# Copying the transposes of q1 as 32-bit words in a quantised feed-forward kernel

### Which function is being tuned?

```python
def act_quant(x):
    scale = 127.0 / jnp.clip(jnp.max(jnp.abs(x), axis=-1, keepdims=True), 1e-05)
    return jnp.clip(jnp.round(x * scale), -128.0, 127.0) / scale
def weight_quant(w):
    scale = 1.0 / jnp.clip(jnp.mean(jnp.abs(w)), 1e-05)
    return jnp.clip(jnp.round(w * scale), -1.0, 1.0) / scale
def bitlinear(x, w, b):
    return jnp.einsum('bsd,fd->bsf', act_quant(rmsnorm(x)), weight_quant(w)) + b
y = x + up(relu(down(x)))                      # per batch: weights scaled by the condition
h = gelu(bitlinear(y, w1, b1))                 # D = 256 -> F = 1024
out = x_in + bitlinear(h, w2, b2)              # F = 1024 -> D = 256, x_in (2, 1024, 256)
```

### Which lines change?

`q1t` keeps its 1536: ScalarE copies 256 words for each partition where it copied 512 halves. A new matmul group, `sum_w1`, picks the column sums of `w1q` into row 9 of each half of a PSUM tile (`pick` is zero but for its tenth column), and VectorE adds that tile to `b1f`, whose tenth row was zero. The tenth row of `inv` is set to -1536 once, so that the bias matmuls (10 rows where they had 9) take 1536 times the column sum off. The lists of calls on all engines are in other orders, shown below for the start and the end.

```diff
+        q1t_words = q1t_ps.bitcast(F32)
...
-        B1_ROWS = 32 + PARTS
+        B1_ROWS = 32 + PARTS + 1
         def half_rows(n):
-            return slice(32 * n, 32 * n + PARTS)
+            return slice(32 * n, 32 * n + PARTS + 1)
...
+                if n == 2:                              # down(n)
+                    pe.wait_ge(w1s_ready, 1)
...
                 if j == 0:                              # add_bias(j, s)
-                    pe.wait_ge(b1_rest, 2)
+                    pe.wait_ge(w1s_ready, 1)
...
+            def sum_w1():
+                pe.wait_ge(pick_set, 1)
+                for n in range(F // HALF):
+                    for c in range(DK):
+                        pe.wait_ge(w1_ready[0 if c == 0 else 1 + n], 1)
+                        mm = pe.matmul(q2t_words[1][32 * n:32 * n + 32, :], pick[:, :], w1q[:, c, HALF * n:HALF * (n + 1)],
+                                       start=(c == 0), stop=(c == DK - 1))
+                mm.then_inc(w1_summed, 1)
...
-                a.activation(q1t[:, k % 2].rearrange("p s k t -> p (s k t)"), q1t_ps, ACT.Copy, bias=-OFFSET)\
+                a.activation(q1t[:, k % 2].rearrange("p s k t -> p (s k t)").bitcast(F32), q1t_words, ACT.Copy)\
                     .then_inc(q1t_ready, 1)
...
+            def add_w1_sums():
+                v.wait_ge(w1_summed, 1)
+                v.wait_ge(b1_rest, 2)
+                v.tensor_tensor(b1f[0:B1_ROWS, :], q2t_words[1][0:B1_ROWS, :], b1f[0:B1_ROWS, :], ALU.add)\
+                    .then_inc(w1s_ready, 1)
...
+            p.memset(pick[:], 0.0).then_inc(zero_set, 1)
...
+            for n in range(2):
+                p.memset(inv[:, :, :, 32 * n + PARTS:32 * n + PARTS + 1], -OFFSET)
+            p.memset(pick[:, PARTS:PARTS + 1], 1.0).then_inc(pick_set, 1)
```

More of the change, by code:

```diff
@@ L63, in adaln_ffn @@
         w2s = sb("w2s", [P, D], F16)
+        pick = sb("pick", [P, 32], F16)
         b1f = sb("b1f", [P, HALF])
@@ L152, in adaln_ffn @@
         w2s_summed, w2s_ready, b1_rest = sem("w2s_summed"), sem("w2s_ready"), sem("b1_rest")
+        pick_set, w1_summed, w1s_ready = sem("pick_set"), sem("w1_summed"), sem("w1s_ready")
         up_done, y_ready, xb_ready = sem("up_done"), sem("y_ready"), sem("xb_ready")
@@ L366, in _ @@
             up(0)
+            keep_busy(6)
+            weight_sum(0)
+            transpose_q1(0)
             keep_busy(3)
-            weight_sum(0)
             down(1)
-            transpose_q1(0)
             up(1)
+            sum_w1()
             first_layer(0, 0)
+            weight_sum(1)
             transpose_inv(0)
@@ L376, in _ @@
             down(2)
+            add_bias(0, 1)
             transpose_q1(1)
-            add_bias(0, 1)
             up(2)
-            weight_sum(1)
+            down(3)
             first_layer(1, 0)
+            transpose_inv(1)
+            up(3)
+            add_bias(1, 0)
             first_layer(1, 1)
-            transpose_inv(1)
-            down(3)
-            add_bias(1, 0)
             add_bias(1, 1)
             transpose_q2(0, 0)
-            up(3)
+            up(4)
             transpose_q1(2)
             sum_w2()
-            up(4)
+            transpose_q2(0, 1)
+            first_layer(2, 0)
             transpose_inv(2)
-            first_layer(2, 0)
-            transpose_q2(0, 1)
+            first_layer(2, 1)
             add_bias(2, 0)
-            first_layer(2, 1)
+            second_layer(0, 0)
+            second_layer(0, 1)
+            add_bias(2, 1)
             transpose_q2(1, 0)
-            add_bias(2, 1)
-            second_layer(0, 1)
+            up(5)
             transpose_q1(3)
-            up(5)
-            second_layer(0, 0)
+            second_layer(1, 0)
             transpose_q2(1, 1)
+            first_layer(3, 0)
             transpose_inv(3)
[L405 to L408, removed]
             second_layer(1, 1)
@@ L411, in _ @@
             down(4)
+            add_bias(3, 0)
+            first_layer(3, 1)
+            transpose_q1(4)
             add_bias(3, 1)
+            second_layer(2, 0)
             transpose_q2(2, 1)
[L414 to L417, removed]
             transpose_inv(4)
             first_layer(4, 0)
+            first_layer(4, 1)
             transpose_q2(3, 0)
             add_bias(4, 0)
-            first_layer(4, 1)
-            up(7)
+            second_layer(2, 1)
+            up(6)
             transpose_q1(5)
@@ L426, in _ @@
             transpose_q2(3, 1)
-            second_layer(3, 0)
             transpose_inv(5)
+            up(7)
             first_layer(5, 0)
             first_layer(5, 1)
+            second_layer(3, 1)
+            add_bias(5, 1)
             add_bias(5, 0)
-            second_layer(3, 1)
             transpose_q2(4, 0)
-            add_bias(5, 1)
+            second_layer(3, 0)
             transpose_q2(4, 1)
@@ L438, in _ @@
             transpose_inv(6)
+            second_layer(4, 1)
             first_layer(6, 0)
-            second_layer(4, 1)
+            transpose_q2(5, 0)
             add_bias(6, 0)
-            transpose_q2(5, 0)
             first_layer(6, 1)
+            add_bias(6, 1)
             transpose_q2(5, 1)
             transpose_q1(7)
-            add_bias(6, 1)
+            second_layer(5, 0)
+            first_layer(7, 0)
+            transpose_inv(7)
             second_layer(5, 1)
-            transpose_inv(7)
-            first_layer(7, 0)
             add_bias(7, 0)
@@ L452, in _ @@
             add_bias(7, 1)
-            second_layer(5, 0)
             transpose_q2(6, 0)
@@ L456, in _ @@
             second_layer(6, 0)
-            transpose_q2(7, 0)
             second_layer(6, 1)
             transpose_q2(7, 1)
+            transpose_q2(7, 0)
+            second_layer(7, 1)
             second_layer(7, 0)
-            second_layer(7, 1)
         @block.scalar
@@ L466, in _ @@
             for n in range(2):
-                a.dma_start(b1f[half_rows(n), :], b1_rows[:, HALF * n:HALF * (n + 1)]).then_inc(b1_in, 16)
+                a.dma_start(b1f[32 * n:32 * n + PARTS, :], b1_rows[:, HALF * n:HALF * (n + 1)]).then_inc(b1_in, 16)
             a.preload_act_table(ACT.Gelu)
@@ L562, in _ @@
             square_y(0)
+            copy_q1t(0)
             round_w1()
@@ L566, in _ @@
             abs_sum_w2()
-            copy_q1t(0)
             copy_invt(0)
@@ L573, in _ @@
             copy_q1t(1)
+            round_w2()
+            relu(3)
             square_y(2)
-            round_w2()
             copy_invt(1)
+            square_g(0, 1)
+            gelu(1, 0)
             lower_w2()
-            gelu(1, 0)
             copy_q2t(0, 0)
-            relu(3)
-            square_g(0, 1)
+            gelu(1, 1)
             copy_q1t(2)
-            gelu(1, 1)
+            square_y(3)
             square_g(0, 0)
             copy_invt(2)
-            square_y(3)
             copy_q2t(0, 1)
             gelu(2, 0)
+            square_g(1, 1)
+            square_y(4)
             copy_q2t(1, 0)
+            square_g(1, 0)
+            copy_q1t(3)
             gelu(2, 1)
-            square_y(4)
-            copy_q1t(3)
-            square_g(1, 1)
+            copy_q2t(1, 1)
             copy_invt(3)
-            square_g(1, 0)
-            copy_q2t(1, 1)
             square_g(2, 1)
-            gelu(3, 0)
-            square_g(2, 0)
+            square_y(5)
             copy_q2t(2, 0)
             relu(4)
-            square_y(5)
+            gelu(3, 0)
+            copy_q1t(4)
+            gelu(3, 1)
+            square_g(2, 0)
             copy_q2t(2, 1)
-            gelu(3, 1)
-            copy_q1t(4)
+            copy_invt(4)
             square_g(3, 1)
-            copy_invt(4)
-            square_g(3, 0)
             copy_q2t(3, 0)
             gelu(4, 0)
-            square_y(6)
+            square_g(3, 0)
             copy_q1t(5)
@@ L616, in _ @@
             square_g(4, 0)
-            square_g(4, 1)
+            square_y(6)
+            square_y(7)
             gelu(5, 0)
             copy_q2t(4, 0)
+            square_g(4, 1)
+            copy_q2t(4, 1)
+            copy_q1t(6)
             gelu(5, 1)
-            copy_q1t(6)
-            copy_q2t(4, 1)
-            square_y(7)
             copy_invt(6)
             square_g(5, 0)
+            square_g(5, 1)
+            copy_q2t(5, 0)
             gelu(6, 0)
-            copy_q2t(5, 0)
+            gelu(6, 1)
+            copy_q1t(7)
             copy_q2t(5, 1)
-            copy_q1t(7)
-            gelu(6, 1)
+            square_g(6, 0)
             copy_invt(7)
-            square_g(5, 1)
+            square_g(6, 1)
             gelu(7, 0)
             gelu(7, 1)
-            square_g(6, 0)
             copy_q2t(6, 0)
-            square_g(6, 1)
             copy_q2t(6, 1)
@@ L640, in _ @@
             quantise_last()
+            copy_q2t(7, 1)
             copy_q2t(7, 0)
-            copy_q2t(7, 1)
         @block.vector
@@ L857, in _ @@
             round_w1(2)
```

(100 more changed lines are left out.)

### Where does the old version spend its time?

One profiled execution on the slowest core, in us unless ns is written; L12 is line 12 of the kernel. 1 busy time (PEld: TensorE's weight loads), 2 busy tenths in 40 slices (PEclk: granted clock), 3 DMA queues, 4 the chain that ended last, 5 costly groups with the idle time before them and its releaser, 6 DMA issues.

```text
span 82.1 us, 1680 instructions
## 1 busy us (share of the span) xinstructions
PE 69.9 (85%) x501; PEld 40.2 (49%) x501; DVE 70.8 (86%) x153; ACT 65.1 (79%) x127; POOL 44.6 (54%) x113
## 2 busy tenths in 40 slices
PE   3999619998895799899999999999999999947740
PEld 1444116133450355376485784574666662846730
DVE  2148779899899999999999999989999989999950
ACT  0601198839759999999999999999999899999600
POOL 6810007865679989582087382088505763974130
PEclk9999995699999999999999999999999999999999
DMA  1888999999200000000030300300030030002033
GB/s 18 288 234 270 413 419 445 413 427 389 85 0 4 8 4 0 4 0 0 0 136 0 128 0 0 128 0 8 0 128 0 0 128 0 4 37 99 0 128 128
DMA packets 3212, 9.18 MB, mean 112 GB/s; under 512 B 370, under 2 KB 882, under 8 KB 2820
## 3 DMA queue, kind: packets, MB, share of 16 engines
q1 hardware_dynamic: 3168, 9.05, 29.2%
q10 hardware_dynamic: 36, 0.04, 0.1%
HBM read 6.98 MB, written 2.10 MB: 111 GB/s over the span
## 4 chain that ended last, share of the span: by engine, by line
DVE 26%; ACT 25%; issue 14%; PE 10%; DMA 10%; POOL 7%; SPq 3%; DVEq 1%; POOLq 0%; ACTq 0%
DMA w<-w_t 10%; ACT g L512 9%; ACT junk L520 7%; DVE mx L649 7%; DVE q L690 6%; ACT junk_y L530 5%; PE q2t_ps L333 3%; DVE step L658 3%; PE h L309 2%; PE out_ps L347 2%; POOL rms L1023 2%; ACT q2t L547 2%; DVE mx L654 2%; DVE y L737 2%; PE up_ps L279 1%
## 5 line engine op out<-in xcount | busy, mean ns | idle before, releaser
L649 DVE TENSOR_REDUCE mx<-g 128x1 f32<-128x1024 f32 x16 | 19.4, 1211 | 0.5 <-ACT g L512 0.3
L512 ACT ACTIVATE g<-h,deq 128x1024 f32<-128x1024 f32 x16 | 18.1, 1136 | 0.0
L520 ACT ACTIVATE junk<-g,sq_scale 128x1024 bf16<-128x1024 f32 x15 | 17.5, 1173 | 0.0
L309 PE MATMUL h<-w1q,q1t 128*128 128x512 f16 x64 | 15.9, 380 | 0.3 <-ACT q1t L536 0.3
L347 PE MATMUL out_ps<-w2q,q2t 128*128 128x256 f16 x112 | 14.4, 273 | 0.0
L1008 POOL TENSOR_TENSOR var<-ms,eps_w 128x2 f32<-128x2 f32 (+1 forms) x10 | 2.7, 266 | 19.2 <-ACT junk_y L530 10.8
L690 DVE TENSOR_SCALAR q<-g,m 128x1024 f32<-128x1024 f32 (+1 forms) x16 | 12.0, 756 | 0.1
L347 PEld LDWEIGHTS out_ps<-w2q,q2t 128*128 128x128 f16 x112 | 11.0, 98 | 1.6 <-issue 0.3
L333 PE MATMUL q2t_ps<-ident,q 128*128 128x128 f16 x128 | 9.7, 220 | 1.2 <-DVE q L690 1.2
L992 POOL TENSOR_TENSOR xx<-xx,b 128x512 f32<-128x512 f32 x8 | 10.1, 1271 | 0.9 <-DMA b<-b_rows 0.8
L547 ACT ACTIVATE q2t<-q2t_ps 128x512 f32<-128x512 f32 x16 | 9.8, 616 | 0.7 <-PE q2t_ps L333 0.7
(11 more groups left out here) (109 smaller groups left out, 113.8 us busy)
## 6 DMA issues: line engine op xcount, KB each, us to landing
xx<-x_both SPq DMA_DIRECT2D x3, 1024.0 KB, 13.2
w<-w_t SPq DMA_DIRECT2D x4, 512.0 KB, 8.9
out<-xx SPq DMA_DIRECT2D x7, 256.0 KB, 2.0
xx<-x_both SPq DMA_DIRECT2D x2, 256.0 KB, 4.7
xx<-x_both SPq DMA_DIRECT2D x1, 512.0 KB, 8.9
upk<-up_pack SPq DMA_DIRECT2D x1, 384.0 KB, 3.3
out<-xx SPq DMA_DIRECT2D x2, 128.0 KB, 1.8
dpk<-down_pack SPq DMA_DIRECT2D x1, 129.0 KB, 2.2
```

The source lines that it names most:

```text
L309: pe.matmul(h[s][:, cols], q1t[:, j % 2, s, c, :], w1q[:, c, cols], start=(c == 0), stop=False)
L512: a.activation(g[:, j % G_RING, s, :], h[s][:, :], ACT.Gelu, scale=deq[:, col:col + 1])\
L520: a.activation(junk[:, j % 2, s, :], g[:, j % G_RING, s, :], ACT.Square, scale=sq_scale[:, 0:1], accum_out=ms[:, col:col + 1]).then_inc(gs ...
L649: v.tensor_reduce(mx[:, col:col + 1], g[:, j % G_RING, s, :], AX.X, ALU.max, apply_absolute_value=True)\
```

### How fast was the old version?

| what | value |
|---|---|
| median of 2 runs | 83.83 us (83.55 to 84.11) |
| profiled execution | 83.86 us, its span 82.1 us |
| granted TensorE clock, mean | 0.979 |
| TensorE matmul (PE) busy | 69.9 us, 85% |
| VectorE (DVE) busy | 70.8 us, 86% |
| ScalarE (ACT) busy | 65.1 us, 79% |
| GpSimd (POOL) busy | 44.6 us, 54% |

### Did it help?

Change in run time: +4.8%.

The changed kernel took 88.26 us (median of 11, 87.37 to 90.47) against 83.84 us for the kernel before in the same comparison; the ratio is 1.048, with a 95% interval of 1.043 to 1.053. The forecast was 83.0 us.

What follows compares the result with a forecast made beforehand. With TensorE, VectorE and ScalarE full, it took VectorE as likeliest to hold the end. Copies -1.2, VectorE's extra +0.7, rest of late start +0.4, orders -0.7 gave -0.8 us: 83.0 us, range 81.8 to 84.2.

Steps and rivals of the forecast that it cites:

- The copies: ScalarE's copies of the q1 transposes: 0.2 us less each, 1.6 us for eight, about 1.2 us of it in ScalarE's full stretch.
- The added work: Ahead of the first bias: four matmuls over w1q, like four that took 1.04 us, and a VectorE addition priced at 0.73 us.
- The late start: First Gelu, at 19.15 us before, expected 0.5 to 0.9 us later, partly paid for by an earlier second weight scale.
- Moved: the orders: New call orders: VectorE saves only from its waits and stalls, such as a 0.98 us step; 0.7 us allowed.
- no engine has room: Between 27 and 76 us; in 40 to 50 us TensorE, VectorE and ScalarE were busy 9.99, 9.85 and 10.00 us.
- The way to the slower side: VectorE stays the limit, ScalarE's 1.2 us worth nothing, start 0.9 us late, one more stalled step 0.8 us: 85.5 us.

### Why was the prediction wrong?

Main cause: the new orders, not the copy. With the new call lists and the old copies the kernel took 88.20 to 91.21 us in four runs, with the new copies and the old call lists 83.71 us (median), beside 84.28 us for the kernel before. The largest part of the loss is two GpSimd additions of b2 that were moved to run beside VectorE's last quantising. Putting these two calls back took the changed kernel from 88.26 to 85.57 us (from 1.048 to 1.018 times the kernel before), and in the traces the last sums from 82.21 to 80.21 us.

The traces of the two kernels nearly add up: 2.0 us by which the last quantising is held up, plus 1.6 us of VectorE's wait for TensorE ahead of it, minus 0.5 us that the same additions cost the kernel before where they stood, plus 0.4 us of the later last stores make 3.5 us; the spans differ by 3.7 us (85.8 and 82.1).

- **The copies: right in size, their worth not shown.** The prediction gave 0.2 us for each of the eight, 1.2 us of the total. They fell from 616 to 402 ns. Alone, with everything they need, they gave a ratio of 0.988 with an interval that reaches 1.000 (0.976 to 1.000). It is chance that this 1% is near the 0.8 us forecast for the whole change: the forecast holds a term for the orders, which that kernel does not have. In the changed kernel the shorter copies became idle time: ScalarE waited 4.2 us for the transposes of the inverse scale, 1.2 us before.
- **The added work: right in size.** Four matmuls were priced at 1.04 us and took 0.93; the addition was priced at 0.73 us and took 0.67.
- **The late start: right in time, wrong in its main source.** The first Gelu was to come 0.5 to 0.9 us later, for the added matmuls and addition and for the weight constants that go ahead of the first scales on GpSimd; it came 0.91 later (20.06 instead of 19.15 us). With the new orders and none of the added work it starts as late, 7.30 us behind the weight scale of w1 (7.29 in the changed kernel, 6.31 before). The traces point to the weight constants: they put the first scales at 14.61 instead of 12.84 us and the transposes of the first inverse scale at 18.48 instead of 17.15 us (they were not moved alone). The delay was made up later, as the Gelu of pair 1, slot 0, started 0.6 us sooner than before; this need not be so, for in the profiled execution with the new copies alone, whose first Gelu came 1.89 us late, the last sums came 1.14 us late.
- **The step that failed: "Moved: the orders".** The prediction allowed them a saving of 0.7 us. Measured alone they cost some 4 us (88.20 and 88.58 us in the two shorter runs, beside 84.28). It named the very mechanism, a VectorE step stretched to 0.98 us beside a GpSimd addition (such a step still takes 1.15 us after the change), but did not look where the diff puts the eight additions. Two of them, 2.5 us when nothing holds them up, stood in the kernel before at 70.73 us, behind the inverse scale of pair 7 and ahead of the dequantisers of step 7. The diff puts them behind the dequantisers of step 7, which wait for the maximum of pair 7: the moment at which VectorE does its last quantising. There the two operations took 3.17 us instead of the 1.14 us that they take with the additions back in their place: 2.0 us, on the path to the end. The prediction began from "no engine has room", and counted TensorE, VectorE and ScalarE; GpSimd was busy for 6.34 of the same 10 us, and it is the place in its list that decided.
- **A second move was not seen at all.** GpSimd's dequantisers of step 6 now stand ahead of the inverse scale of pair 7, and they wait for a maximum of pair 6. GpSimd stood idle for 1.49 us with the inverse scale behind it; TensorE and then VectorE (1.63 us) waited in turn. Putting that back alone took the kernel from 88.26 to 87.09 us (ratio 1.030, 1.015 to 1.045), and the last Gelus from 71.86 to 70.18 us.
- **The way to the slower side** was named, one more stalled step and a late start for 85.5 us, but priced as one step of 0.8 us. The stalls are as long as what stands in the way, two additions of 1.27 us.

Both moves and the order of the last sums put back left 84.91 us, a ratio of 1.015. The trace shows where most of these 1.3 us can sit: the two additions then meet another quantising (1.65 us instead of 0.75) and a step (0.44 instead of 0.16), 1.2 us where the kernel before loses 0.5 us, and the last sums wait 1.05 us instead of 0.72. Whether the rest of the new orders gains or loses was not settled: no kernel was run with them and without any collision. The last Gelus, for one, still start 3.06 us behind the end of those of pair 6 with the inverse scale put back alone, where it was 1.28 us before; what that costs was not tried. The later last stores (0.91 us instead of 0.51 behind the start of the last sums) were read from the traces; summing slot 0 first won little of it back, since its second layer still came last.

How a stall arises is in the overlaps. Beside an addition on GpSimd a quantising, a step and the sum of squares, all with operands in SBUF only, were stretched. The sums that read one of their two tensors from PSUM were not (two took 0.88 us beside an addition, as without), nor was a maximum (1.21 us either way). The Trainium skill, page "SBUF — State Buffer", section "Who interferes with whom", says that VectorE and GpSimd share one pair of SBUF ports, taken for a whole instruction by whichever comes first, and that a VectorE operation contends for it when it reads two SBUF tensors, against a GpSimd operation that reads SBUF, or when it is, for example, a tensor_scalar in a two-port mode. The traces agree: in the kernel before with these two additions alone moved, the quantising that began first kept its 0.48 us, while the additions behind it took 3.73 us instead of 2.50 and held up the sum of squares, 2.31 us instead of 1.22. That kernel took 85.16 us (ratio 1.014, 1.004 to 1.025). There the end was set by GpSimd itself: its last dequantising stands behind the additions and began as they ended, at 78.95 us, though its input was there at 77.87 us.

### What carries over to other kernels?

When a diff reorders calls, each moved call is work with a place of its own: find what it now waits for, what it will run beside at that moment, and who waits for it, on the path to the end first of all. A GpSimd operation over large SBUF tiles belongs where VectorE works from PSUM, reduces or waits, and neither a long call nor one that waits for something late must stand ahead of one that others need early. An engine with little to do (GpSimd, 53% busy) can still set the end through the order of its list.

### What was not expected of the hardware?

The same hold-up of VectorE was followed by a lower TensorE clock in one execution and not in another. While a quantising was held up beside a GpSimd addition, TensorE was 0.65 us busy in the window from 76 to 78 us, and in the next window its granted clock was 0.50, the 1.2 GHz level: the last second layer but one, of eight matmuls, took 1.91 us, where it took 1.04 us at the full clock. This showed in the profiled execution with the inverse scale put back alone; in that of the changed kernel, where the same quantising was held up and TensorE was busy for 0.93 and 0.94 us in the windows from 76 and 78 us, the granted clock from 76 us on was 0.99.

The last two additions and two quantising operations, once they had met, took turns: 3.18 us for the additions and 3.17 us for the quantising side by side, where alone they took 2.50 and 1.14 us. Their ends alternate: an addition at 77.59 us, a quantising at 77.88, an addition at 79.00, a quantising at 79.56. So they did not run at the same time at a lower rate; the span of each holds the other's work.
